# Selective scan of a perceiver block: states held in PSUM, inputs added by TensorE

### What is the reference?

```python
def _reference_tuple_inner(x, Win, bin, Wx, bx, Wdt, bdt, A_log, Dp, Wout, bout):
    xz = x @ Win + bin
    xs, z = jnp.split(xz, 2, axis=-1)          # 512 features each
    xs = jax.nn.silu(xs)
    xp = xs @ Wx + bx
    dp, Bs, Cs = ...                           # rank 16, 16 states, 16 states
    delta = jax.nn.softplus(dp @ Wdt + bdt)
    A = -jnp.exp(A_log)
    def step(h, inp):                          # one token of all 32 batches; 64 steps
        x_t, d_t, B_t, C_t = inp
        dA = jnp.exp(d_t[:, :, None] * A)
        h = dA * h + (d_t * x_t)[:, :, None] * B_t[:, None, :]
        return h, jnp.einsum('bdn,bn->bd', h, C_t)
    ...
    y = (hidden + xs * Dp) * jax.nn.silu(z)
    return y @ Wout + bout
...
x = x + xattn(layernorm(x), ctx_1024)
x = x + ssm(layernorm(x))
x = x + ffn(layernorm(x))                      # 8 experts, top 2
```

### Which lines change?

The state of a step lives in two PSUM tensors of 2 groups x 512. VectorE multiplies the state by the decay in place; TensorE adds B times dtx to it by four matmuls (64 rows x 128 columns, on either half of the rows; B lies on diagonals, with zeros where another group stands). ScalarE computes the decays in SBUF and copies every new state to SBUF, in a ring of 8. The sum over states then runs for four steps at once, accumulating over the groups in PSUM, one to two tiles later. Delta and dtx are stored side by side to HBM in the projections, and each step loads both, four copies of 32 rows x 1024. GpSimd does 1024 and 640 columns of delta times A, VectorE the other 384, and VectorE also the diagonals of B and C. Masks and that part of A stand in PSUM. In the scan the diff below shows only the new lines; those that go are the bodies listed above.

```diff
...
+            for n in range(TT):
+                sp.wait_ge(dtx_done, n + 1)
+                sp.dma_start(of_steps(d)[n * P:(n + 1) * P, :], s.steps[:, n, :, :].rearrange("p i n -> p (i n)")) \
+                    .then_inc(steps_stored, 16)
...
-                nc.scalar.copy(s.dtx[:, n, :], banks[(DT + n) % BANKS][:, :]).then_inc(dt_raw, 1)
+                nc.scalar.copy(s.steps[:, n, 1, :], banks[(DT + n) % BANKS][:, :]).then_inc(dt_raw, 1)
...
+def of_steps(d):
+    return d.results[0:4 * TOK, :].rearrange("(r a) n -> r (a n)", a=4)
...
+        DVE_FEATURES = 192
+        POOL_FEATURES = INNER - DVE_FEATURES
+        LOADS, DS, CS, BS, HS = 6, 4, 12, 3, 8
...
+        a_rep = s.a_rep
+        h = s.h + [sb(f"h{i}", [P, NG, INNER])[:, :, :] for i in range(HS - len(s.h))]
+        state = [ctx.enter_context(nc.psum_tensor(f"state{i}", [P, 2, INNER], F32)) for i in range(2)]
+        y_steps = [ctx.enter_context(nc.psum_tensor(f"y_steps{i}", [P, INNER], F32)) for i in range(2)]
+        y = ctx.enter_context(nc.psum_tensor("y", [P, KI, P], F32))
+        fixed = ctx.enter_context(nc.psum_tensor("fixed", [P, BANK], F32))
+        same_batch = fixed[:, 2 * DVE_FEATURES:2 * DVE_FEATURES + BATCH]
+        a_rest = fixed[:, 0:2 * DVE_FEATURES].rearrange("p (g n) -> p g n", g=2)
...
+            for t in range(STEPS):
+                if t >= LOADS:
+                    sp.wait_ge(added, 2 * (t - LOADS) + 2)
+                rows = of_steps(d)[t * BATCH:(t + 1) * BATCH, :]
                 for q in range(NQ):
+                    sp.dma_start(steps_in[t % LOADS][BATCH * q:BATCH * (q + 1), :, :].rearrange("p i n -> p (i n)"),
+                                 rows).then_inc(steps_loaded[t % LOADS], 16)
+                if t == 0:
+                    for q in range(NQ):
+                        sp.dma_start(c_of[BATCH * q:BATCH * (q + 1), :, :],
+                                     d.bc[1].rearrange("(g q) (b t) -> q b g t", q=NQ, b=BATCH)[q]).then_inc(bc_loaded, 16)
+                    sp.wait_ge(b_cleared, 1)
+                    for g in range(NG):
+                        first = 2 * BATCH * (g % 2)
+                        sp.dma_start(b_of[first:first + BATCH, g // 2, :, :],
+                                     d.bc[0].rearrange("(g q) (b t) -> g b q t", q=NQ, b=BATCH)[g]).then_inc(bc_loaded, 16)
...
         @block.gpsimd
         def _(pool):
             pool.wait_ge(a_made, NG)
+            for t in range(1, STEPS):
+                pool.wait_ge(steps_loaded[t % LOADS], 16 * NQ * (t // LOADS + 1))
                 for i in range(2):
+                    u = 2 * (t - 1) + i
+                    if u >= DS:
+                        pool.wait_ge(kept_done, u - DS + 1)
+                    n = POOL_FEATURES if i == 1 else INNER
+                    nc.gpsimd.tensor_tensor(decay[u % DS][:, :, 0:n],
+                                            steps_in[t % LOADS][:, 0:1, 0:n].to_broadcast([P, 2, n]),
+                                            a_rep[:, 2 * i:2 * i + 2, 0:n], ALU.mult).then_inc(pool_arg_done, 1)
         @block.scalar
         def _(act):
             act.wait_ge(a_turned, NG)
             for g in range(NG):
+                nc.scalar.activation(a_rep[:, g, :], state[g // 2][:, g % 2, :], ACT.Exp).then_inc(a_made, 1)
+            def decays(t, i):
+                u = 2 * (t - 1) + i
+                act.wait_ge(pool_arg_done, u + 1)
+                if i == 1:
+                    act.wait_ge(dve_arg_done, t)
+                nc.scalar.activation(decay[u % DS][:, :, :], decay[u % DS][:, :, :], ACT.Exp, scale=-1.0) \
+                    .then_inc(decay_done, 1)
+            def copy(t, i):
+                act.wait_ge(added, 2 * t + i + 1)
+                if t >= HS:
+                    act.wait_ge(steps_summed, (t - HS) // TILE_STEPS + 1)
+                nc.scalar.copy(h[t % HS][:, 2 * i:2 * i + 2, :], state[i][:, :, :]).then_inc(h_copied, 1)
             act.wait_ge(a_made, NG)
+            decays(1, 0)
             for t in range(STEPS):
+                copy(t, 0)
+                if t + 1 < STEPS:
+                    decays(t + 1, 1)
+                copy(t, 1)
+                if t + 2 < STEPS:
+                    decays(t + 2, 0)
         @block.vector
         def _(dve):
...
+            nc.vector.tensor_reduce(same_batch, s.ident[:, :].rearrange("p (q b) -> p b q", q=NQ), AX, ALU.add) \
                 .then_inc(batches_matched, 1)
+            nc.vector.memset(b_of[:, :, :, :], 0.0).then_inc(b_cleared, 1)
+            def b_diagonals(t):
+                if t >= BS:
+                    dve.wait_ge(added, 2 * (t - BS) + 2)
+                shape = [P, 2 * NQ, BATCH]
+                nc.vector.tensor_tensor(b_diag[t % BS][:, :, :, :].rearrange("p i q b -> p (i q) b"),
+                                        b_of[:, :, :, t:t + 1].rearrange("p i q a -> p (i q) a").to_broadcast(shape),
+                                        same_batch.rearrange("p (a b) -> p a b", a=1).to_broadcast(shape),
+                                        ALU.mult).then_inc(b_diag_done, 1)
+            def c_diagonals(t):
+                if t >= CS:
+                    dve.wait_ge(steps_summed, (t - CS) // TILE_STEPS + 1)
+                shape = [P, NG, BATCH]
+                nc.vector.tensor_tensor(c_diag[t % CS][:, :, :], c_of[:, :, t:t + 1].to_broadcast(shape),
+                                        same_batch.rearrange("p (a b) -> p a b", a=1).to_broadcast(shape),
+                                        ALU.mult).then_inc(c_diag_done, 1)
+            def rest_of_argument(t):
+                u = 2 * (t - 1) + 1
+                dve.wait_ge(steps_loaded[t % LOADS], 16 * NQ * (t // LOADS + 1))
+                if u >= DS:
+                    dve.wait_ge(kept_done, u - DS + 1)
+                nc.vector.tensor_tensor(decay[u % DS][:, :, POOL_FEATURES:INNER],
+                                        steps_in[t % LOADS][:, 0:1, POOL_FEATURES:INNER].to_broadcast([P, 2, DVE_FEATURES]),
+                                        a_rest, ALU.mult).then_inc(dve_arg_done, 1)
+            def keep(t, i):
+                u = 2 * (t - 1) + i
+                dve.wait_ge(decay_done, u + 1)
+                dve.wait_ge(h_copied, 2 * (t - 1) + i + 1)
+                nc.vector.tensor_tensor(state[i][:, :, :], decay[u % DS][:, :, :], state[i][:, :, :], ALU.mult) \
+                    .then_inc(kept_done, 1)
+            def copy_steps(n):
+                dve.wait_ge(steps_summed, n + 1)
+                if n >= 2:
+                    dve.wait_ge(y_summed, n - 1)
+                nc.vector.tensor_copy(part[n % 2][:, :], y_steps[n % 2][:, :]).then_inc(steps_copied, 1)
+            def gate(n):
+                dve.wait_ge(y_summed, n + 1)
+                dve.wait_ge(z_loaded[n % 2], 16 * (n // 2 + 1))
+                nc.vector.tensor_tensor(s.y[:, :, n * P:(n + 1) * P], y[:, :, :], z[n % 2][:, :, :], ALU.mult) \
+                    .then_inc(y_done, 1)
             dve.wait_ge(batches_matched, 1)
             dve.wait_ge(bc_loaded, 16 * 2 * NQ)
+            dve.wait_ge(a_made, NG)
+            nc.vector.tensor_copy(a_rest, a_rep[:, 2:4, POOL_FEATURES:INNER]).then_inc(a_parted, 1)
+            dve.wait_ge(a_parted, 1)
+            b_diagonals(0)
+            b_diagonals(1)
+            c_diagonals(0)
+            rest_of_argument(1)
+            for t in range(1, STEPS):
+                n, step = divmod(t, TILE_STEPS)
+                keep(t, 0)
+                if t + 1 < STEPS:
+                    b_diagonals(t + 1)
+                c_diagonals(t)
+                if n >= 3 and step == 1:
+                    gate(n - 3)
+                keep(t, 1)
+                if t + 1 < STEPS:
+                    rest_of_argument(t + 1)
+                if n >= 2 and step == 0:
+                    copy_steps(n - 2)
+            gate(TT - 3)
+            copy_steps(TT - 2)
+            copy_steps(TT - 1)
+            gate(TT - 2)
             gate(TT - 1)
         @block.tensor
...
+            def add(t, i):
+                if t == 0:
+                    pe.wait_ge(a_made, NG)
+                else:
+                    pe.wait_ge(kept_done, 2 * (t - 1) + i + 1)
+                if i == 0:
+                    pe.wait_ge(steps_loaded[t % LOADS], 16 * NQ * (t // LOADS + 1))
+                if i == 0:
+                    pe.wait_ge(b_diag_done, t + 1)
+                for j in range(2):
+                    rows = slice(2 * BATCH * j, 2 * BATCH * (j + 1))
+                    last = nc.tensor.matmul(state[i][:, j, :], b_diag[t % BS][rows, i, :, :].rearrange("p q b -> p (q b)"),
+                                            steps_in[t % LOADS][rows, 1, :], start=(t == 0), stop=True,
+                                            skip_group_check=True)
+                last.then_inc(added, 1)
+            def sum_states(n, g):
+                if g == 0:
+                    pe.wait_ge(c_diag_done, TILE_STEPS * (n + 1))
```

(140 more changed lines are left out.)

117 lines of the change are left out of this document (15 added, 102 removed).

### What does the profiler show before the change?

One profiled execution on the slowest core, in us unless ns is written; L12 is line 12 of the kernel. 1 busy time (PEld: TensorE's weight loads), 2 busy tenths in 40 slices (PEclk: granted clock), 3 DMA queues, 4 the chain that ended last, 5 costly groups with the idle time before them and its releaser, 6 DMA issues. The chain is left out here.

```text
span 2454.1 us, 65059 instructions
## 1 busy us (share of the span) xinstructions
PE 2254.3 (92%) x28672; PEld 1852.3 (75%) x28672; DVE 1537.6 (63%) x2661; ACT 1161.9 (47%) x1605; POOL 875.4 (36%) x637
## 2 busy tenths in 40 slices
PE   5999999999999999999999978967999999399994
PEld 3899999999999999998999966433444447299994
DVE  4555556565655556555555524277998985688885
ACT  2455555555555555555555533634444441165651
POOL 2221222222122222222222120127988982155551
PEclk8999999999999999999999988876565658599997
DMA  2111111111111111111111020014321220556664
GB/s 87 42 46 38 47 44 45 40 42 50 38 45 46 39 46 38 53 38 45 40 45 46 18 79 25 5 54 119 91 65 52 62 55 1 189 197 223 217 224 130
DMA packets 128381, 172.24 MB, mean 70 GB/s; under 512 B 17457, under 2 KB 108593, under 8 KB 127938
## 3 DMA queue, kind: packets, MB, share of 16 engines
q1 hardware_dynamic: 118290, 151.41, 20.6%
q0 software_dynamic: 4416, 12.06, 1.5%
q10 hardware_dynamic: 5392, 4.59, 0.6%
HBM read 128.05 MB, written 23.20 MB: 62 GB/s over the span
## 5 line engine op out<-in xcount | busy, mean ns | idle before, releaser
L503 DVE TENSOR_REDUCE max_part<-work 128x1 f32<-128x384 f32 (+1 forms) x1024 | 539.1, 570 | 239.3 <-PE work L631 215.9
L566 ACT ACTIVATE probs<-scores 128x1024 f32<-128x1024 f32 (+1 forms) x416 | 423.7, 1027 | 397.5 <-PE scores L656 381.9
L463 POOL TENSOR_TENSOR ctx_lo<-ctx_whole,ctx_hi 128x768 fp32r<-128x768 f32 (+1 forms) x128 | 232.1, 1814 | 1035.1 <-DVE ctx_hi L486 1027.3
L498 DVE SCALAR_TENSOR_TENSOR keys_lo<-work,bk,keys_hi 128x384 fp32r<-128x384 f32 (+1 forms) x256 | 162.6, 635 | 263.6 <-ACT keys_hi L545 263.6
L1161 POOL TENSOR_TENSOR xn_T<-delta_rep,xn 128x1024 f32<-128x1024 f32 x128 | 299.2, 2359 | 73.0 <-ACT xn L1178 37.0
L621 PE MATMUL work<-wv_hi,ctx_hi 128*128 128x256 f32 (+1 forms) x832 | 243.0, 292 | 2.0
L650 PE MATMUL scores<-q_hi,keys_hi 64*128 64x256 f32 (+1 forms) x1664 | 241.9, 283 | 0.0
L650 PE MATMUL scores<-q_lo,keys_hi 64*128 64x256 f32 (+1 forms) x1664 | 237.3, 277 | 0.0
L650 PE MATMUL scores<-q_hi,keys_lo 64*128 64x256 f32 (+1 forms) x1664 | 237.3, 277 | 0.0
L670 PE MATMUL acc<-probs,values 128*17 128x64 f32 x13312 | 230.5, 220 | 4.0 <-ACT probs L566 4.0
L621 PE MATMUL work<-wv_hi,ctx_lo 128*128 128x256 f32 (+1 forms) x832 | 233.7, 281 | 0.0
(11 more groups left out here) (230 smaller groups left out, 4809.7 us busy)
## 6 DMA issues: line engine op xcount, KB each, us to landing
xs<-in_w_T SPq DMA_DIRECT2D x46, 1024.0 KB, 7.1
ctx_whole<-in_ctx_T SPq DMA_DIRECT2D x96, 384.0 KB, 3.2
delta_rep<-delta SPq DMA_DIRECT2D x256, 64.0 KB, 2.0
ctx_whole<-in_ctx_T SPq DMA_DIRECT2D x32, 449.0 KB, 3.4
scratch_mixed<-mixed ACTq DMA_DIRECT2D x32, 128.0 KB, 1.7
mixed_b<-scratch_mixed SPq DMA_DIRECT2D x4, 1024.0 KB, 13.4
scratch_z<-z SPq DMA_DIRECT2D x16, 256.0 KB, 2.3
zg<-scratch_z SPq DMA_DIRECT2D x16, 256.0 KB, 3.1
```

What stands on the lines that cost most here:

```text
L463: nc.gpsimd.tensor_tensor(ctx_lo[c][:, :, 0:n], s.ctx_whole[c % 2][:, :, 0:n], ctx_hi[c][:, :, 0:n].bitcast(F32), ALU.subtract).then_inc(l ...
L498: nc.vector.scalar_tensor_tensor(keys_lo[par][:, m, start:start + n], bank[:, 0:n], s.bk[:, m:m + 1], keys_hi[par][:, m, start:start + n]. ...
L503: nc.vector.reduce_max(max_part[par][:, place(pair), c:c + 1], bank[:, 0:CHUNKS[c][1]], AX) \
L566: nc.scalar.activation(probs[slot][0:rows, :], scores[slot][0:rows, :], ACT.Exp, scale=1.0 / HD ** 0.5).then_inc(exp_done, 1)
```

### How fast was the old version?

| what | number |
|---|---|
| median of the timed runs | 2461.84 us |
| the profiled execution | 2455.81 us (span 2454.1 us) |
| the scan: first spreading of dtx to last sum over states | from 1670.4 to 2037 us |
| a step of the scan from 1762.95 to 1768.66 us | 5.71 us |
| projections ahead of the scan: times x (VectorE), last L965 matmuls | until about 1643.6 us and 1654.6 us |
| whole span, busy: PE, DVE, ACT, POOL | 92%, 63%, 47%, 36% |

### What happened to the run time?

Change in run time: -4.0%.

The changed kernel takes 2364.7 us (2363.2 to 2367.2) against 2462.25 us, medians of 4 runs each: a ratio of 0.9598, with a 95% interval of 0.9586 to 0.9611, or 97.5 us less. The profiled execution of the kernel before took 2455.81 us, 6 us less than the median, so the two profiles lie 92.3 us apart and not 97.5.

What follows compares the result with a forecast made beforehand. It took TensorE's clock to decide: ScalarE sets about 4.3 us at the upper clock, 4.8 us a step expected. 60 us less in the scan, minus 7, 3 and 4 given back, nets 46: 2415 us, between 2375 and 2460.

Steps and rivals of the forecast that it cites:

- the share of time at the upper clock: In the new scan, TensorE was expected at the upper clock for some three quarters of the time, giving 4.8 us a step.
- the stated 6.9 us: Scan step if TensorE stays at the lower clock; kernel then about 2550 us; chance of slower 0.11.
- 5.73 us for the old step: Old scan step in the forecast's saving: 64 x (5.73 - 4.8) = 60 us less.
- The reason given for the upper clock: New scan as dense as the projections, where TensorE held 1.00, with the narrow 32-column matmuls gone.
- The step at the upper clock: Scan: ScalarE, four passes over 1024 columns (4.1 us), sets about 4.3 us; VectorE 3.9, GpSimd 3.8, TensorE about 3.9.
- The two halves of TensorE's rows side by side: Scan: condition for TensorE's work to take about 3.9 us a step at the upper clock.
- Given back: Losses set against the scan's 60 us: 7 us for stores and z, 3 for the start, 4 for the tail.
- storing 8 MB of delta and dtx: Stores to HBM in front of z in the same queue, with z's ring of four waiting: 7 us lost.
- z's ring: Ring of four for z, expected to wait behind the delta and dtx stores; part of the 7 us.
- The start: Before the scan's steps: first loads and diagonals, 3 us lost.
- the tail: End of the scan: a longer tail of sums, turns and gates, 4 us lost.
- VectorE's small instructions by length alone: Scan step: about 1.1 us for the diagonals and VectorE's part of the arguments, within its 3.9 us.

### Why was the prediction right in direction and too small?

The main cause of the 97.5 us: before, three engines had about 5 us of work or more in a step of the scan (one token of all batches). VectorE had 4.9 us (products and additions, in a plain step at TensorE's upper clock), GpSimd 5.1 us (two products and a diagonal), and TensorE 5.7 us at its lower clock. VectorE and TensorE held the step in turn: after the start VectorE waited 31.8 us for TensorE to spread dtx, and only 0.9 us for the exponentials that follow GpSimd, which was next in line. The change relieves all three, so that a step falls from 5.61 to 4.15 us.

That neither VectorE nor TensorE alone is enough is shown by runs of the kernel before; GpSimd alone was not relieved, and by those 0.9 us little was to be had there. With only VectorE's additions halved it took 2448.8 us, 17 less; TensorE was busy for 40.00 of 40 us at a clock of 0.50 in three of seven stretches. With only the sum over states done twice, which brought the clock from 0.60 to 0.84, it took 2437.8 us, 25 less. With both, and GpSimd's second product cut to 640 columns, it took 2381.0 us, 84 less, and a step 4.44 us. The first two together without GpSimd's relief were not run; that the step would then stop near 5.1 us is argued from GpSimd's own work. The rest, from 4.44 to 4.15 us, fits the diagonals of C (they weigh the states in the sum) leaving GpSimd, 0.41 us a step, but GpSimd also waited 15 us for delta in that run; neither was run by itself.

Point by point:

- **The step that failed: the share of time at the upper clock.** The forecast took the upper clock for three quarters of the scan, and so 4.8 us a step where the upper clock alone gave 4.3. The granted clock was 1.00 from 1700 us to the end of the scan, and 0.93 in the 20 us before. So the allowance of 0.5 us a step, 64 x 0.5 = 32 us, did not come; it is the largest part of the 51 us that were missed. (Three quarters at 4.3 and one at the stated 6.9 us are 4.95 and not 4.8 us: done right, the sum would have missed by more.) A further 10 us lie in the step at the upper clock and 7 in what was to be given back. The other differences nearly cancel; one is that the forecast took 5.73 us for the old step, the whole scan over 64, where it is 5.61 from product to product.
- **The reason given for the upper clock** was a scan as dense in TensorE work as the projections, without the narrow 32-column matmuls of before. Neither half of it was needed. With three of four sums and nearly all turns left out, the clock was still 0.94 and the kernel took 2356.1 us. With the narrow matmuls all in place, in the run of 2381.0 us, it was 0.96. What holds the clock up stayed open, and that the forecast leaned to the upper level at all was in part luck. The Trainium skill (TensorE: Matmul & The Clock Gate, Part 1) says that the clock is gated and that activity releases the gate. The run with doubled sums agrees, with 0.60 rising to 0.84. The busy time of the records would not have told it: before the change, stretches with TensorE busy for 20.00 of 20 us were granted 0.50.
- **The step at the upper clock: 4.3 us forecast with ScalarE setting it, 4.15 measured.** 64 x 0.15 = 10 us. Durations were right (products 1.23, additions 1.13, copies 1.01, exponentials 1.06 us). ScalarE has the most, 4.13 us by lengths, and 20 of the 25 us that VectorE waits from 1700 to 1920 us are for its copies. But ScalarE also waits, mostly for TensorE's additions, and four engines are busy for 17.8 to 18.9 of 20 us, so that it sets the step alone is not shown. GpSimd is close behind: with 64 columns on VectorE in place of 384, its products took 4.6 us, the step 4.52 and the kernel 2386.0 us.
- **The two halves of TensorE's rows side by side**: right, the two matmuls of an addition (four records) took 1.13 us, as long as one matmul.
- **Given back, 14 us forecast, 7 measured.** The 7 us for storing 8 MB of delta and dtx did not come: from 1640 to 1660 us the transfers ran at 282 GB/s with a DMA share of 0.76, against 153 GB/s and 0.40 before, and the projections ended 0.4 us earlier than before. The wait for z's ring did come, 9.1 us on ScalarE, but TensorE stood still for only 0.5 us of it. The start took 1.7 us more in place of 3, the tail 5.1 in place of 4.
- **A term that was missing: where VectorE's operands lie.** The forecast added VectorE's small instructions by length alone, 1.1 us, and 1.24 us were measured; that this came near rests on one operand of each standing in PSUM. With the mask and the part of A in SBUF, and nothing else changed, the kernel took 2480.0 us: the diagonals of C waited for GpSimd's product to end and took 2.45 us in place of 0.28. Placing them in PSUM is worth 115 us, and without it the change would have lost 17 us against the kernel before.

### What carries over to other kernels?

When several engines stand close to the step, relieving one of them shows little (17 us for VectorE alone, 25 for TensorE's clock alone, 84 for both together with GpSimd's relief), so price a change by the next engine in line, at each clock that TensorE has been granted. Where work moves to VectorE beside a busy GpSimd, see that its instructions do not take two inputs from SBUF: one operand in PSUM was the difference between 2364.7 and 2480.0 us here. A forecast that hangs on TensorE's clock should give a time for each level, and not a mean of them.

### What did the runs show of the hardware that was not expected?

- TensorE's records filled 20.00 of 20 us at a granted clock of 0.50 in the old scan, while a thinned new scan with 28 to 30 of 40 us busy was granted 0.91 to 0.99: a busy share in records doesn't tell the clock.
- More TensorE work made a kernel faster: doubling the sums over states, 25 us less.
- Of three VectorE instructions with two SBUF inputs in a step, one took nearly the whole wait (0.28 to 2.45 us), the others little (0.41 to 0.53, 0.55 to 0.55). That which one waits is a matter of what GpSimd is doing then is likely, but was not tested by itself.
